# The three weighted values of an attention window are summed on POOL instead of PE, and PE takes its work in another order

### What does this kernel compute?

```python
x = layer_norm(input_feature, g1, b1)                 # (32, 256, 128), float32
q, k, v = x @ Wq + bq, x @ Wk + bk, x @ Wv + bv
out_f = local_attn(windows(q, False), windows(k, False), windows(v, False))[:, :, 1, :]
out_r = local_attn(windows(q, True), windows(k, True), windows(v, True))[:, :, 1, :]
out = concatenate([out_f, out_r], axis=2) @ Wfb + bfb
out = gelu(layer_norm(out + x, g2, b2) @ Wo + bo)
x = layernorm(input_feature + out)
...                                                   # softmax over 8 experts, top 2
out = hs @ w2s[0]                                     # shared expert
out = out.at[token_idx].add(out_routed)               # routed experts
return layernorm(x + out)
```

### Which lines change?

For groups 6 to 15 POOL adds the three parts of `pv` into its first part, one addition after another in place, and PE turns only that part, four matmuls in place of twelve. Groups 0 to 5 and the last group, 16, are summed on PE as before. The counts on the semaphore `s_pv` follow, through a new function `summed`. In the steps that also have the shared expert's output (t from 9), PE takes queries, attention, logits, keys, shared output in this order; it was attention, keys, logits, shared output, queries. The earlier steps keep their order. DVE may overwrite `prob` once the multiplies of the group before are done, without its sums.

```diff
+        SUMMED = 6
+        def summed(g):
+            return done(g) + (W - 1) * max(min(done(g), LAST) - SUMMED, 0)
@@ POOL, body, after the three multiplies of group g
                     ins.then_inc(s_pv, 1)
+                    for j in range(1, W if SUMMED <= g < LAST else 1):
+                        pool.wait_ge(s_pv, summed(g) - W + j)
+                        pool.tensor_tensor(pv[:, 0], pv[:, 0], pv[:, j], ALU.add).then_inc(s_pv, 1)
@@ DVE, soft_prob
-                wait(dve, s_pv, done(g - 1))
+                wait(dve, s_pv, summed(g - 2) + 1 if g > 0 else 0)
@@ ACT, copy of keys and values
-                    wait(act, s_pv, done(g - 3))
+                    wait(act, s_pv, summed(g - 3))
@@ PE: the five parts of body become functions
+            def attention(t, g, rg):
+                pe.wait_ge(s_pv, summed(g))
+                wait(pe, s_at, done(g - 1))
+                parts = 1 if g >= SUMMED else W
+                for i in range(G):
+                    for j in range(parts):
+                        mm = turn(ps_t1[:, i], pv[:, j, i], i == 0 and j == 0, j == parts - 1)
+                mm.then_inc(s_atmm, 1)
+            def keys(t, g, rg):
...
+            def logits(t, g, rg):
...
+            def shared_out(t, g):
...
+            def queries(t, g, rg):
...
@@ PE, body
-                attention of t - 3; keys of t - 1; logits of t - 7; shared output of t - 8; queries of t - 1
+                late = runs(t - 8, 1)
+                if runs(t - 1) and late:
+                    queries(t, t - 1, (r - 1) % RING)
+                if runs(t - 3):
+                    attention(t, t - 3, (r - 3) % RING)
+                if runs(t - 1) and not late:
+                    keys(t, t - 1, (r - 1) % RING)
+                if runs(t - 7, 1):
+                    logits(t, t - 7, (r - 7) % RING)
+                if runs(t - 1) and late:
+                    keys(t, t - 1, (r - 1) % RING)
+                if late:
+                    shared_out(t, t - 8)
+                if runs(t - 1) and not late:
+                    queries(t, t - 1, (r - 1) % RING)
@@ PE, attention of the last group, after the loop
-                pe.wait_ge(s_pv, done(g))
+                pe.wait_ge(s_pv, summed(g))
```

More of the change, by code:

```diff
@@ L1340, in _ @@
             keep_warm(9)
+            def attention(t, g, rg):
[7 more added lines that the diff above has]
+            def keys(t, g, rg):
+                pe.wait_ge(s_xT, done(g))
+                wait(pe, s_kv, done(g - 1))
+                wait(pe, s_shid, done(t - 8, 1))
+                for h in range(2):
+                    for i in range(2 * h, 2 * h + 2):
+                        mm = pe.matmul(ps_kv[:, i].rearrange("p k d -> p (k d)"), xT[:, rg, i], wqkv[:, D:3 * D],
+                                       start=True, stop=True, skip_group_check=True)
+                mm.then_inc(s_kvmm, 1)
+            def logits(t, g, rg):
+                pe.wait_ge(s_x1T, done(g, 1))
+                for i in range(G):
+                    mm = pe.matmul(ps_logit[:, i], x1T[:, rg % 2, i], gate_t, start=True, stop=True, skip_group_check=True)
+                mm.then_inc(s_logit, 1)
+            def shared_out(t, g):
+                pe.wait_ge(s_shid, done(g, 1))
+                pe.wait_ge(s_gz, done(t - 5, 1))
+                for i in range(G):
+                    mm = pe.matmul(ps_z[:, i], sh_hT[:, i], wall[:, E, 2], start=True, stop=True, skip_group_check=True)
+                mm.then_inc(s_shout, 1)
+            def queries(t, g, rg):
+                wait(pe, s_prod, done(g - 1))
+                bias(ps_q[:], 0, D, G)
+                for i in range(G):
+                    mm = add(ps_q[:, i], xT[:, (rg - 1) % RING, G - 1] if i == 0 else xT[:, rg, i - 1], wqkv[:, 0:D], True)
+                mm.then_inc(s_qmm, 1)
             def body(t, r):
@@ L1418, in body @@
                     mm.then_inc(s_x1t, 1)
-                g, rg = t - 3, (r - 3) % RING
-                if runs(g):
-                    pe.wait_ge(s_pv, done(g))
[L1422 to L1460, removed]
+                late = runs(t - 8, 1)
+                if runs(t - 1) and late:
+                    queries(t, t - 1, (r - 1) % RING)
@@ L1461, in body @@
+                if 1 <= t < 5:
                     keep_warm(6)
```

### What does the profiler show before the change?

One profiled execution on the slowest core, in us unless ns is written; L12 is line 12 of the kernel. 1 busy time (PEld: TensorE's weight loads), 2 busy tenths in 40 slices (PEclk: granted clock), 3 DMA queues, 4 the chain that ended last, 5 costly groups with the idle time before them and its releaser, 6 DMA issues.

```text
span 485.8 us, 11005 instructions
## 1 busy us (share of the span) xinstructions
PE 421.6 (87%) x2710; PEld 342.3 (70%) x2710; DVE 360.7 (74%) x1591; ACT 328.2 (68%) x822; POOL 258.0 (53%) x261
## 2 busy tenths in 40 slices
PE   2677988989999999999899874989999999999920
PEld 0345767778788888887786532867988898888910
DVE  5276677799999999989869840567888888888850
ACT  1355489999999999997699501656666676667610
POOL 2013233334565576566575750055777777777772
PEclk9798999999999999999899887899999999999975
DMA  5421002110222221102111263444433343444200
GB/s 177 166 71 60 22 7 75 51 45 3 87 89 89 72 82 48 54 33 78 44 68 55 101 209 104 118 140 135 107 105 113 108 117 109 122 117 107 71 0 0
DMA packets 28949, 40.80 MB, mean 84 GB/s; under 512 B 5402, under 2 KB 21542, under 8 KB 28762
## 3 DMA queue, kind: packets, MB, share of 16 engines
q1 hardware_dynamic: 21866, 26.43, 19.1%
q0 software_dynamic: 6016, 12.74, 7.5%
q10 hardware_dynamic: 1008, 0.93, 0.6%
HBM read 23.50 MB, written 18.41 MB: 86 GB/s over the span
## 4 chain that ended last, share of the span: by engine, by line
PE 56%; ACT 10%; issue 7%; SPq 6%; DVE 3%; POOL 3%; DMA 1%; POOLq 0%; DVEq 0%; ACTq 0%
PE ps_kv L1625 7%; PE ps_kv L1626 7%; PE ps_y L1329 5%; PE ps_kv L1434 3%; PE ps_t L1326 3%; PE ps_y L1635 3%; PE ps_z L1329 2%; PE ps_q L1329 2%; PE ps_z L1450 2%; PE ps_t L1618 2%; PE ps_y L1636 2%; PE ps_q L1636 2%; PE ps_q L1635 2%; PE ps_s L1642 2%; PE ps_z L1642 2%
## 5 line engine op out<-in xcount | busy, mean ns | idle before, releaser
L557 POOL DMA_INDIRECT out<-xs x92 | 92.7, 1008 | 46.3 <-DVE xs L1037 27.8
L488 POOL TENSOR_TENSOR pv<-kv,prob 128x512 f32<-128x512 f32 x48 | 50.8, 1084 | 106.3 <-DVE prob L740 106.3
L1305 ACT ACTIVATE silu<-ps_kv,xs 128x128 f32<-128x128 f32 x184 | 57.6, 364 | 45.7 <-PE ps_kv L1626 45.7
L1005 DVE SCALAR_TENSOR_TENSOR hid<-ps_kv,xs,silu 128x128 f32<-128x128 f32 x184 | 55.8, 345 | 18.4 <-ACT silu L1305 18.4
L1625 PE MATMUL ps_kv<-wall,xsT 128*128 x184 | 57.7, 396 | 0.6 <-issue 0.2
L1626 PE MATMUL ps_kv<-wall,xsT 128*128 x184 | 56.1, 387 | 0.0
L477 POOL DMA_INDIRECT queue_dram<-x1g,slot x36 | 36.6, 1017 | 9.6 <-issue 9.3
L1626 PEld LDWEIGHTS ps_kv<-wall,xsT 128*128 128x128 f32 x184 | 35.7, 195 | 5.2
L1298 ACT ACTIVATE xsT<-ps_t 128x128 f32<-128x128 f32 x92 | 25.0, 272 | 20.3 <-PE ps_t L1618 20.1
L1037 DVE TENSOR_SCALAR xs<-xs,o_mv,o_rs 128x128 f32<-128x128 f32 x92 | 31.7, 348 | 8.3 <-POOL o_rs L552 7.8
L552 POOL TENSOR_TENSOR o_rs<-o_ve,minus_half 128x4 f32<-128x4 f32 x23 | 24.4, 1059 | 25.0 <-DVE o_ve L1032 24.9
(11 more groups left out here) (196 smaller groups left out, 1118.6 us busy)
## 6 DMA issues: line engine op xcount, KB each, us to landing
xs<-queue_dram SPq DMA_DIRECT2D x92, 130.0 KB, 2.2
x_both<-in_L_attn_input_feature SPq DMA_DIRECT2D x31, 256.0 KB, 2.9
queue_dram<-pad SPq DMA_DIRECT2D x22, 130.0 KB, 2.0
wall<-in_experts SPq DMA_DIRECT2D x1, 1728.0 KB, 10.9
out<-xs POOLq DMA_INDIRECT x92, 2.4
queue_dram<-x1g,slot POOLq DMA_INDIRECT x64, 2.9
queue_dram<-pad ACTq DMA_DIRECT2D x7, 130.0 KB, 3.1
packed<-in_packed SPq DMA_DIRECT2D x1, 674.5 KB, 3.9
```

Source lines behind the costliest of these rows:

```text
L488: ins = pool.tensor_tensor(pv[:, j].rearrange("p g (h d) -> p g h d", h=HEADS), kv[:, G * rg + j:G * rg + j + G, 1].rearrange("p g (h d) - ...
L557: pool.indirect_dma_start(out_rows, bass.IndirectOffsetOnAxis(ap=xs[:, rb, WHERE:WHERE + 1].bitcast(U32), axis=0), xs[:, rb, D:2 * D], Non ...
L1005: ins = dve.scalar_tensor_tensor(hid[:, q, k], ps_h[q][:, 2 * k + 1], xs[:, rb, SCORE + k:SCORE + k + 1], silu[:, q, k], ALU.mult, ALU.mult)
L1305: ins = act.activation(silu[:, q, k], ps_h[q][:, 2 * k], ACT.Silu, scale=xs[:, rb, SCORE + k:SCORE + k + 1])
```

### How fast was the old version?

| | us |
|---|---|
| median of 3 runs | 485.59 (484.2 to 486.65) |
| profiled execution: its own time | 487.67 |
| profiled execution: span in the trace | 485.8 |
| PE busy in the span | 421.6 (87%) |
| DVE busy | 360.7 (74%) |
| ACT busy | 328.2 (68%) |
| POOL busy | 258.0 (53%) |

### Faster or slower?

Change in run time: -1.2%.

The changed kernel takes 480.67 us (median of 6 runs, 478.55 to 483.74); the kernel before, timed beside it, 486.12 us (483.59 to 488.13). The ratio is 0.9881 with a 95% interval of 0.9846 to 0.9916: faster by 1.2%, between 0.8% and 1.5%. The profiled execution took 480.71 us, with a span of 478.9.

The account below looks back on a forecast made before the run. The prediction took TensorE (PE) as the limit in groups 6 to 15, at 13.90 us a step. Its terms summed to 485.6 - 6.5 + 1.0 = 480.1, taken as 480.5 us, with a range of 476.8 to 485.5.

Parts of the forecast that it names:

- The saving on PE, forecast at 0.87 us a step: Attention on PE, groups 6 to 15: eight of twelve turned products go, 0.87 us per step, 8.7 us in ten steps.
- The order of PE's work moves, its amount otherwise not: PE's steps for groups 6 to 15: apart from the eight products removed, PE's work is only reordered.
- cover for POOL: Queries put ahead of attention, 0.32 + 1.09 us, move its start from 161.77 to 163.2 while POOL's sums run.
- The step, expected at 13.2 to 13.3 us: Each loop step for groups 6 to 15: 13.90 us before, expected 13.2 to 13.3 after.
- ACT's and DVE's load, 12.9 us of a step: Loop step: DVE and ACT busy 23.13 and 23.17 of 25 us, so next to nothing is left at 13.03 us.
- 13.03: Loop step in us if all of the 0.87 us came through; the prediction expected not all would.
- the term of 0.65 us a step: Loop, groups 6 to 15: expected gain of about 0.65 us in each of ten steps, 6.5 us in the sum.
- The additions ready 0.9 us before PE: POOL's two sums in a loop step: end at about 162.3 us, about 0.9 us before attention at 163.2.
- The last step gives back 1 us: Last of the ten steps: no queries left to cover POOL's sums, so about 1 us is lost.
- POOL slowing DVE, the way to the other side at 488.5 us: Full loop: POOL's sums slow DVE or come late, over 1 us per step, 14.2 us steps; slower overall had chance 0.11.

### Why was the prediction right, and where a term was off?

**The main cause.** The kernel is 1.2% faster because PE does eight 128x128 products less in each of ten steps, 1.31 to 0.44 us, and that time lies on the chain that sets the step. POOL's additions of 1.3 us each run beside it: with them taken away the kernel measured 0.9854 of the time before against 0.9881 with them, two intervals that overlap, and most steps kept their length. The order is what makes this possible. Additions on POOL with PE's old order left the kernel at 0.9984 of the time before, the new order without the additions made it 1.0044.

**The saving on PE, forecast at 0.87 us a step: right.** With PE in the new order, a step was 14.19 us with twelve products and 13.32 with four.

**"The order of PE's work moves, its amount otherwise not": true of the amount, and too little said.** The prediction treated the new order as cover for POOL and gave it no price. It has one. The keys now come late in the step, so ACT's copy of them waits, and a circle forms, a chain of waits that comes back to where it began one step later: PE from the output product `ps_z` to the end of the keys, 8.10 us, then ACT's copy of them, `ex`, `xh`, `x1g` and `yT`, 5.22 us. That is the 13.32. With the order alone, twelve products still in it, the step was 14.19 us, 0.29 above the 13.90 of before. This is where a part of the 0.87 us went.

**The step, expected at 13.2 to 13.3 us: a little too low.** The prediction took ACT's and DVE's load, 12.9 us of a step, as the reason for not getting 13.03. The level of 13.32 is close, but the reason is the circle of PE and ACT and not the busy time of one engine. And every fourth group has a second copy of 0.59 us on ACT, which hid behind PE before and now shows, 13.80 us. With that copy left out those steps took 13.32. So the term of 0.65 us a step was mis-sized. The nine steps up to the last (100.32 to 221.20 us) took 13.43 us on average, a gain of 0.47 us each, 4.2 us in all; seven of them (113.64 to 208.18 us), without the first and the last of the nine, took 13.51, a gain of 0.39.

**The additions ready 0.9 us before PE: right in kind, the margin much smaller.** In the first step with sums they ended 0.9 us before PE took them, in the second too late, by 0.3 us, then 0.6 us ahead in the long steps and only 0.1 us in the steps of 13.32 us. A second circle lies behind that: from the attention on PE (172.61) through logits, keys and shared output, then DVE's softmax, which waits 0.34 us for the shared output, to the end of POOL's next additions (185.80) it is 13.19 us. So POOL was covered, but the step could not have fallen much below 13.2 us. What stood in the prediction only as cover for POOL, the queries ahead of the attention, does a second thing: they give ACT the time to copy the turned `x1`, `x1T`, which the logits need. With the queries last PE waited for `x1T` and hardly for POOL, and the step grew to 14.20 us, a circle of PE and ACT with the queries' 1.41 us inside it. The keys behind the logits do a third: with them in front, POOL's sums, attention, keys, logits and DVE's softmax closed a circle of 14.0 us, and the kernel took 0.9996 of the time before. Without the 1.73 us of the keys in it that circle would be 12.3 us, an estimate from the two, which does not limit.

**The last step gives back 1 us: seen, smaller in effect.** PE waited 1.91 us for POOL there, and the logits and shared products behind that wait ran at the lower clock (1.68 and 2.06 us in place of 0.96 and 1.14). Against the kernel without the additions the stretch was 0.76 us longer, and against the kernel before 0.36, which had waited 2.07 us for ACT a little later in it.

**The sum.** The terms of the prediction add up to a gain of 5.5 us; 5.45 were measured between the medians. The trace explains less: the loop stretch, the ten changed steps with the last, gives 3.9 us (134.15 to 130.29), and the rest lies before the change acts (2.2 us) and in the drain, the work on the last groups behind the loop (1.2 us), less 0.4 in the second half. The interval, 0.8% to 1.5%, is 4.1 to 7.5 us. So the total agreed better than its terms, in part by luck: the per-step term was too large, and something of 1 to 2 us outside the loop made up for it. It isn't settled what. Single executions differ by that much, 46.8 to 50.2 us in the drain alone over the eight kernels. But kernels without a gain in the loop point the same way: with the additions and PE's old order the loop stretch was 1.2 us longer than before and the median 1.1 us lower, with the new order alone 2.9 us longer and only 1.2 us higher, each with an interval of about 1.7 to 2 us to both sides.

**POOL slowing DVE, the way to the other side at 488.5 us: not borne out.** Beside the additions DVE works mostly on the shared expert and the slots. Of its longer operations there, the product `sh_hT` took 686 ns before and 686 ns after, and `sh_u` 688 and 681:

```profile
L729 DVE SCALAR_TENSOR_TENSOR sh_hT<-sh_u,ps_kv 128x512 f32<-128x512 f32 x7 | 4.8, 686 | 0.2
L726 DVE SCALAR_TENSOR_TENSOR sh_u<-sh_t,ps_kv 128x512 f32<-128x512 f32 x7 | 4.8, 681 | 1.7 <-ACT sh_t L1134 1.7
```

The Trainium skill, GPSIMD Engine Reference, Specifications, says that POOL's SBUF interfaces are shared with DVE and that DVE instructions with two SBUF inputs contend. The additions do not test that: the two operations above read one of their inputs from PSUM, and DVE's operations on two SBUF tiles, such as `dif` (358 ns before and after), ran at other times in each run with the additions. But for POOL's multiplies the trace agrees. In the last step of the loop, DVE adds the bias to the edge columns of `kv` from two SBUF tiles (L605). Beside the multiplies it took 0.98 us, where the same operation took 0.75 at 24.4 us with POOL idle, and one of the three multiplies took 1.52 us in place of 1.07. In the kernel before they meet too, with 3.59 us for the three multiplies in place of 3.15 and 1.62 us for DVE's operation, which lies on the chain of waits there.

### What carries over to other kernels?

When work leaves the engine that limits a pipelined step, look for the circles that run just below it, through which engines they pass and what stands inside them; the gain ends at the next circle, not at the next engine's busy time. The order of calls on the limiting engine decides which work is inside which circle: here one call moved (the keys) was worth the whole gain. Work that occurs in every fourth step only counts as soon as its engine is on the chain.

### What did the runs show of the hardware?

A change of ACT's function table took 1.28 us, twice a step, and nothing more: in the changed kernel the load begins at 155.05, 0.02 us after the activation ahead of it, and the next activation follows it at once (start us, us, engine, line):

```profile
155.05 1.28 ACT L1130 ACT_TABLE_LOAD   x1
...
156.34 0.60 ACT L1130 ACTIVATE gz<-ps_z 128x512 f32<-128x512 f32 x1
```

The Trainium skill, ScalarE: Activation LUTs, What ACT_TABLE_LOAD costs, gives 1283 ns for the load, with which this agrees, and about 1380 ns more for a drain, which this trace does not show; the measurement decides, and a switch is 1.3 us here.

After PE's wait of 1.91 us in the last step of the loop it worked at the lower of its two clock levels for a while, 1.2 in place of 2.4 GHz: the eight logits there took 1.68 us where they take 0.96, and the granted clock was 0.86 from 220 to 230 us and 0.80 from 230 to 240. The kernel before waited 2.07 us at 234.6 and fell too (0.93 and 0.90 from 230 to 250). The length of the one wait did not decide it: the kernel without the additions fell (0.69 from 230 to 240) behind waits of 0.86 and 1.67 us, and the one with the additions in the old order waited 1.21 and 1.78 us near the same place and stayed at 1.00. The length of the drain, up to the second set of products that bridge the wait for the plan of the second half, ranged from 46.8 to 50.2 us over the kernels. The two longest had 0.71 and 0.69 from 230 to 240 us.
